# The last stage's attention scores as four products of 32 rows, issued behind the context product

**Profile.** How to read it: one execution, slowest core, us unless ns; L and a number is a source line. 1 busy time by engine, 2 the same in 40 slices (tenths; PEclk the granted TensorE clock), 3 DMA queues, 4 the chain that set the end, 5 groups by cost and what they waited for, 6 DMA issues and landing times.

```text
span 449.3 us, 10266 instructions
## 1 busy us (share of the span) xinstructions
PE 379.7 (85%) x3220; PEld 280.6 (62%) x3220; DVE 328.0 (73%) x1021; ACT 294.5 (66%) x1281; POOL 213.3 (47%) x223
## 2 busy tenths in 40 slices
PE   3459697978998879999436999999999999999972
PEld 1225363647887768888324676666777776666651
DVE  4767887985556887777642677777778777777875
ACT  3058785876235345555111699999999999999881
POOL 7947959620026667777642333333333333333323
PEclk9598796999899999999655799999999999999997
DMA  8905455300000000000000000000000000000001
GB/s 300 374 9 180 144 170 145 108 0 3 1 1 0 2 1 0 1 3 0 0 1 0 2 1 1 2 2 2 1 2 2 2 1 2 3 1 2 8 13 30
DMA packets 10901, 17.14 MB, mean 38 GB/s; under 512 B 736, under 2 KB 8032, under 8 KB 10720
## 3 DMA queue, kind: packets, MB, share of 16 engines
q1 hardware_dynamic: 10848, 16.49, 11.1%
HBM read 15.96 MB, written 0.52 MB: 37 GB/s over the span
## 4 chain that ended last, share of the span: by engine, by line
PE 42%; DVE 3%; issue 2%; POOL 2%; ACT 1%; DVEq 0%; POOLq 0%; ACTq 0%
PE ps L737 11%; PE ps L724 10%; PE ps L799 6%; PE ps L761 3%; PE ps L771 3%; PE ps L763 3%; PE ps L762 3%; PE ps L769 2%; PE ps L781 1%; POOL big_c L425 1%; PE ps L661 0%; DVE nmax L1319 0%; POOL big_b L451 0%; DVE big_a L1344 0%; DVE nmr_l L1305 0%
## 5 line engine op out<-in xcount | busy, mean ns | idle before, releaser
L961 ACT ACTIVATE big_c<-ps,nmax 128x128 f32<-128x128 f32 x384 | 135.1, 395 | 8.8 <-DVE nmax L1319 8.8
L961 ACT ACTIVATION_READ_ACCUMULATOR big_c<-ps,nmax 128x1 f32 x384 | 90.8, 237 | 0.0
L1319 DVE TENSOR_REDUCE nmax<-ps 128x4 f32<-128x512 f32 x96 | 61.8, 686 | 32.5 <-PE ps L737 32.5
L451 POOL TENSOR_TENSOR big_b<-big_a,half 128x512 f32<-128x512 f32 x48 | 49.9, 1040 | 59.4 <-DVE big_a L1344 59.4
L724 PE MATMUL ps<-ident,big_c 128*128 128x128 f32 x384 | 60.3, 280 | 0.0
L849 ACT ACTIVATE big_c<-big_a,nmax 128x128 f32<-128x128 f32 x128 | 49.6, 389 | 15.8 <-DVE nmax L1037 15.4
L737 PE MATMUL ps<-big_b,big_a 64*128 64x512 f32 x192 | 55.7, 658 | 0.0
L724 PEld LDWEIGHTS ps<-ident,big_c 128*128 128x128 f32 x384 | 42.6, 141 | 10.4 <-ACT big_c L961 10.0
L521 PE MATMUL ps<-big_b,nodesT 128*128 128x512 f32 x64 | 37.0, 695 | 14.1 <-DVE big_b L1074 14.0
L444 POOL COPY rrow<-rden 128x128 f32<-128x128 f32 x48 | 13.9, 289 | 69.2 <-DVE rden L1329 69.2
L799 PEld LDWEIGHTS ps<-big_d,v 128*32 128x32 f32 x768 | 18.1, 109 | 36.6 <-issue 36.6
(11 more groups left out here) (176 smaller groups left out, 858.5 us busy)
## 6 DMA issues: line engine op xcount, KB each, us to landing
big_a<-in_fside SPq DMA_DIRECT2D x16, 512.0 KB, 4.3
wd<-in_wd SPq DMA_DIRECT2D x6, 512.0 KB, 5.7
wb<-in_wb SPq DMA_DIRECT2D x1, 2052.0 KB, 15.0
x_all<-in_x SPq DMA_DIRECT2D x1, 512.0 KB, 3.5
ctxT<-in_ctxT SPq DMA_DIRECT2D x1, 512.0 KB, 4.3
rows<-in_rows SPq DMA_DIRECT2D x1, 512.0 KB, 5.5
out<-wb SPq DMA_DIRECT2D x8, 64.0 KB, 1.6
wa<-in_wa SPq DMA_DIRECT2D x1, 320.0 KB, 4.7
```

The source lines that it names most:

```text
L451: pool.tensor_tensor(km3[:, i % 3, :, :], qk[:, b, 1, :].unsqueeze(1).to_broadcast([E, H3 // 2, T]), half3[:, :].unsqueeze(2).to_broadcast ...
L961: act.activation(p3[:, i % 2, 4 * k + h, :], ps[:, score_bank(i) + k, 128 * h:128 * h + 128], ACT.Exp, bias=nmax3[:, i % 2, 4 * k + h:4 * ...
L1319: dve.tensor_reduce(nmax3[:, i % 2, 4 * k:4 * k + 4], ps[:, score_bank(i) + k, :].rearrange("p (h k) -> p h k", k=T), AX_X, ALU.max, negat ...
```

**Timings so far.**

| what | value |
|---|---|
| time, median of 3 runs | 451.09 us (448.5 to 452.06) |
| the profiled execution: its own time | 451.06 us |
| its span | 449.3 us |
| granted TensorE clock, mean of the span | 0.921 |
| TensorE busy | 379.7 us (85%) |
| VectorE busy | 328.0 us (73%) |
| ScalarE busy | 294.5 us (66%) |
| GpSimd busy | 213.3 us (47%) |

**Reference program.**

```python
q = ew[c, 0] * (nodes[in_q] @ We[eq] + be[eq])
k = ew[c, 1] * (nodes[in_k] @ We[ek] + be[ek])
v = ew[c, 2] * (nodes[in_v] @ We[ev] + be[ev])
# _mha(q, k, v, Wq[c], Wk[c], Wv[c], Wo[c]):
scores = jnp.einsum('bqhd,bkhd->bhqk', qh, kh) / jnp.sqrt(jnp.asarray(dh, q.dtype))
attn = jax.nn.softmax(scores, axis=-1)
ctx = jnp.einsum('bhqk,bkhd->bqhd', attn, vh).reshape(B, S, d)
o = ctx @ wo
nodes[c] = act_w[c] * o + q
```

**Patch.** The keys are now written for two heads at once per 32 rows, and an item's scores are four products of 32 rows and 256 columns. PSUM banks 0 to 5 become a ring of three pairs: an item's eight score blocks take two pairs, and its probabilities are turned into its own second pair. TensorE turns both halves of an item together, at the head of a step; the output product goes ahead of the projections, and the scores go behind the context product. VectorE's maxima go behind the scaling of the context (`ctxn`). ScalarE's order stays as it was. Branches that were never taken (`AFTER`, `EARLY`) are dropped.

```diff
@@ tiles and helpers
-        km3 = part(flat_b, 0, 3, H3 // 2, T)
+        km3 = part(flat_b, 0, 3, 2, T)
-        def score_bank(i):
-            return 0 if i <= EARLY - 3 else 2 * ((i - EARLY + 3) % 2)
+        def first_pair(i):
+            return 2 * i % 3
+        def second_pair(i):
+            return (2 * i + 1) % 3
+        def score_at(i, h):
+            pair = first_pair(i) if h < 4 else second_pair(i)
+            return 2 * pair + h // 2 % 2, 128 * (h % 2)
@@ GpSimd
+            pool.tensor_tensor(pair3[:, :], half3[:, 0:2], half3[:, 2:4], ALU.add).then_inc(s["half_ready"], 1)
...
-                        pool.wait_ge(s["d_s_ps"], 2 * (i - 2))
+                        pool.wait_ge(s["d_s_ps"], 4 * (i - 2))
                     pool.tensor_tensor(km3[:, i % 3, :, :],
-                                       qk[:, b, 1, :].unsqueeze(1).to_broadcast([E, H3 // 2, T]),
-                                       half3[:, :].unsqueeze(2).to_broadcast([E, H3 // 2, T]),
+                                       qk[:, b, 1, :].unsqueeze(1).to_broadcast([E, 2, T]),
+                                       pair3[:, :].unsqueeze(2).to_broadcast([E, 2, T]),
                                        ALU.mult).then_inc(s["d_km"], 1)
@@ TensorE
                 def turn(i, k):
-                    pe.wait_ge(s["d_exp"], 8 * i + 4 * k + 4)
-                    if i >= 1:
-                        pe.wait_ge(s["d_pT_act" if k else "d_pT_dve"], i)
+                    pe.wait_ge(s["d_exp"], 8 * i + 8)
                     for h in range(4):
-                        last = pe.transpose(ps[:, 4 + k, 128 * h:128 * h + 128], p3[:, i % 2, 4 * k + h, :],
-                                            ident[:, :])
+                        last = pe.transpose(ps[:, 2 * second_pair(i) + k, 128 * h:128 * h + 128],
+                                            p3[:, i % 2, 4 * k + h, :], ident[:, :])
...
-                def scores(i, bank, before):
+                def scores(i):
                     pe.wait_ge(s["d_km"], i + 1)
-                    if before >= 0:
-                        pe.wait_ge(s["d_exp"], 8 * before + 8)
-                    if bank:
+                    if i >= 1:
+                        pe.wait_ge(s["d_exp"], 8 * (i - 1) + 4)
+                    if i >= 2:
+                        pe.wait_ge(s["d_pT_dve"], i - 1)
+                        pe.wait_ge(s["d_pT_act"], i - 1)
+                    else:
                         pe.wait_ge(s["n_xnT"], NB)
-                    for k in range(2):
-                        pe.matmul(ps[:, bank + k, :], qk[64 * k:64 * k + 64, b, 0, :],
-                                  km3[64 * k:64 * k + 64, i % 3, :, :],
+                    for j in range(4):
+                        bank, _ = score_at(i, 2 * j)
+                        pe.matmul(ps[:, bank, 0:256], qk[32 * j:32 * j + 32, b, 0, :],
+                                  km3[32 * j:32 * j + 32, i % 3, :, :],
                                   start=True, stop=True).then_inc(s["d_s_ps"], 1)
...
                 if back is not None:
                     turn(back, 0)
+                    turn(back, 1)
...
+                if (i := at(5)) is not None:
...
+                    pe.matmul(ps[:, 6, 384:512], wo3[:, c, :], ctxn[:, i % 2, :], start=False,
+                              stop=True).then_inc(s["d_o_ps"], 1)
                 if (i := at(0)) is not None:
...
                     pe.matmul(ps[:, 6, 256:384], nodesT[:, sv, b, :], wf[:, c, 2, :], start=True,
                               stop=True).then_inc(s["d_proj_ps"], 1)
-                if (i := at(5)) is not None:
...
-                    pe.matmul(ps[:, 6, 384:512], wo3[:, c, :], ctxn[:, i % 2, :], start=False,
-                              stop=True).then_inc(s["d_o_ps"], 1)
-                if back is not None:
-                    turn(back, 1)
...
-                if (i := at(2)) is not None and not (early and step < EARLY):
-                    scores(i, score_bank(i), i - 1 if i < EARLY - 2 else i - 2)
                 if back is not None:
                     pe.wait_ge(s["d_pT_dve"], back + 1)
                     pe.wait_ge(s["d_pT_act"], back + 1)
                     pe.wait_ge(s["d_r"], back + 1)
...
                     last.then_inc(s["d_pv_ps"], 1)
+                if (i := at(2)) is not None:
+                    scores(i)
@@ ScalarE
-                        act.activation(p3[:, i % 2, 4 * k + h, :],
-                                       ps[:, score_bank(i) + k, 128 * h:128 * h + 128], ACT.Exp,
+                        bank, col = score_at(i, 4 * k + h)
+                        act.activation(p3[:, i % 2, 4 * k + h, :], ps[:, bank, col:col + 128], ACT.Exp,
...
-                    act.activation(p3T[:, 4:8, :], ps[:, 5, :], ACT.Copy).then_inc(s["d_pT_act"], 1)
+                    act.activation(p3T[:, 4:8, :], ps[:, 2 * second_pair(i) + 1, :], ACT.Copy).then_inc(s["d_pT_act"], 1)
@@ VectorE
-                if (i := at(2)) is not None and not (early and step < EARLY):
-                    maxima(i)
...
                     dve.tensor_tensor(ctxn[:, back % 2, :], ps[:, 7, 0:128], r_bc[:, back % 2, :],
                                       ALU.mult).then_inc(s["d_ctxn"], 1)
+                if (i := at(2)) is not None:
+                    for k, pair in enumerate((first_pair(i), second_pair(i))):
+                        dve.wait_ge(s["d_s_ps"], 4 * i + 2 * k + 2)
+                        dve.tensor_reduce(nmax3[:, i % 2, 4 * k:4 * k + 4].rearrange("p (j h) -> p j h", h=2),
+                                          ps[:, 2 * pair:2 * pair + 2, 0:256].rearrange("p j (h k) -> p j h k", k=T),
+                                          AX_X, ALU.max, negate=True).then_inc(s["d_max"], 1)
```

More of the change, by code:

```diff
@@ L114, in xattn_ffn_kernel @@
         half3 = sb("half3", [128, H3 // 2])
+        pair3 = sb("pair3", [128, 2])
         minus_half = sb("minus_half", [128, NB])
@@ L248, in xattn_ffn_kernel @@
         NLAG = 3
-        AFTER = {}
-        EARLY = 0
         def turn_slots(n):
@@ L340, in _ @@
                                ALU.add).then_inc(s["half_ready"], 1)
+            pool.wait_ge(s["half_ready"], 1)
+            pool.tensor_tensor(pair3[:, :], half3[:, 0:2], half3[:, 2:4], ALU.add).then_inc(s["half_ready"], 1)
             pool.wait_ge(s["a_veps"], 1)
@@ L462, in _ @@
             each_batch(attn0, 2, {NB: lambda: rstd_b(0)})
-            pool.wait_ge(s["half_ready"], 1)
+            pool.wait_ge(s["half_ready"], 2)
             for t in range(STEPS):
                 experts_attn1(t)
-                if t in AFTER:
-                    over_items(nodes, *AFTER[t])
-            over_items(nodes, EARLY, NI + 8)
+            over_items(nodes, 0, NI + 8)
         @block.tensor
@@ L753, in nodes @@
                         pe.wait_ge(s["d_node"], at(6) + 1)
+                if (i := at(5)) is not None:
+                    c, b = ITEMS[i]
+                    (sq, _, _), _ = node_sources(c)
+                    pe.wait_ge(s["f_wres"], 1)
+                    pe.matmul(ps[:, 6, 384:512], wres[:, c, :], nodesT[:, sq, b, :], start=True, stop=False)
+                    pe.wait_ge(s["d_ctxn"], i + 1)
+                    pe.matmul(ps[:, 6, 384:512], wo3[:, c, :], ctxn[:, i % 2, :], start=False,
+                              stop=True).then_inc(s["d_o_ps"], 1)
                 if (i := at(0)) is not None:
@@ L1332, in nodes @@
                         dve.wait_ge(s["d_pv_ps"], back)
-                    dve.tensor_copy(p3T[:, 0:4, :].rearrange("p h t -> p (h t)"), ps[:, 4, :]).then_inc(s["d_pT_dve"], 1)
+                    dve.tensor_copy(p3T[:, 0:4, :].rearrange("p h t -> p (h t)"),
+                                    ps[:, 2 * second_pair(back), :]).then_inc(s["d_pT_dve"], 1)
                 if (i := at(0)) is not None:
```

**Estimate beforehand.** The prediction took a loop through ScalarE, TensorE and VectorE of 4.24 us per item as the bound, 0.36 us over 3.88; times 48 items, 17 us more, so 467 us, range 454 to 480.

**Effect.** Change in run time: +5.2%.

| kernel | median | lowest to highest | runs |
|---|---|---|---|
| before | 450.46 us | 448.5 to 452.06 | 4 |
| changed | 473.61 us | 473.14 to 474.39 | 4 |

The changed kernel takes 1.0518 times the time of before (95% interval 1.0471 to 1.0565): 23 us more. The profiled execution took 473.14 us with a span of 471.4 us, at a mean granted TensorE clock of 0.924 (0.921 before).

What follows compares the result with a forecast made beforehand.

Steps and rivals of the forecast that it cites:

- The main cause: Last stage: scores now stand behind the context product, which waits for ScalarE's r_bc; before, they started 0.49 us ahead of it.
- TensorE was the limit before, and the smaller products relieve it: Last stage: TensorE busy 25.00 us of 25; score products fall from 1.13 to about 0.65 us, its need to 3.4 per item.
- The loop of 4.24 us: Last stage: exponentials, copy, r_bc, context product, scores, first maximum and handovers through three engines take 4.24 us per item, against 3.88.
- handovers: Passing between engines in the last stage's loop, claimed to take 0.1 us per item in all.
- The maxima behind VectorE's scaling of the context: Last stage, VectorE: maxima now stand behind ctxn, and the next step's first four exponentials need them; no separate size given.
- ScalarE stands still for about 0.7 us per item, and TensorE is idle too: Last stage: ScalarE was to idle about 0.7 us per item; TensorE was to idle too, with no size given.
- 48 items times 0.36 us are 17 us: Last stage: each of 48 items was to take 0.36 us more than 3.88 us, 17 us in all.
- The other side, 435 us at ScalarE's own pace of 3.55 us: Last stage: loop shorter than summed, ScalarE sets 3.55 us per item, kernel 435 us; faster by over 1% had chance 0.10.
- The smaller GpSimd product is off the path: Last stage: the smaller POOL product was claimed to be off the path; no size given.

**Why the prediction was right.**

The forecast was 467 us with a range of 454 to 480, slower with a chance of 0.82; 473.61 us against 450.46 were measured.

**The main cause.** The change puts an item's scores behind the context product of an earlier item. That product waits for `r_bc` (ScalarE's copy of the turned reciprocal row sums), and the next step's first four exponentials wait for the maxima of those scores, after which ScalarE makes its copy of the turned probabilities and the next `r_bc`. This closes a loop through ScalarE, TensorE and VectorE that an item can't be shorter than: 4.37 us against 3.88 us before, 47 times. Made alone on the kernel before, with its old products and banks, this order took 490.39 us against 449.51. Undone alone on the changed kernel, it gave 459.74 us, against 473.61 us; undone together with the other change of TensorE's order (turning both halves of an item at once, with the output product ahead of the projections), it gave 446.59 us. So the 32-row products and the bank ring aren't the cause.

**TensorE was the limit before, and the smaller products relieve it.** Right: TensorE was busy 25.00 us of 25, and the score products went from 1.13 us to 0.71 us (0.65 was forecast). What it then needs per item was put at 3.4 us, which was a little low: in the changed kernel the item's 4.37 us less the wait for `r_bc`, 0.75 us, leave 3.62, and in the kernel of 446.59 us 3.76 less 0.22 us idle leave 3.54. The Trainium skill, "TensorEngine Tiling (Array Packing)", section "Theoretical Speedup", gives up to four times for 32 rows. Here the two products of 64 rows had run side by side already, as the four did now, and the time went to 0.63 of what it was (0.71 us for 1.13), with half the columns.

**The loop of 4.24 us.** The forecast added up a loop through ScalarE, TensorE and VectorE as the shortest time of an item. The loop was named rightly and was 0.13 us short in the sum; 47 times that are 6.1 of the 6.6 us that the forecast missed by. Forecast against measured: four exponentials 1.45 and 1.39; copy to `r_bc` 0.49 and 0.47; context product 0.6 and 0.57; scores 0.65 and 0.71; first maximum 0.65 and 0.69; `r_bc` 0.3 and 0.30; and handovers 0.1 in all, where 0.14 went from `r_bc` to the context product, 0.07 from the scores to the maximum and 0.03 from the maximum to the exponential. The term that was mis-sized is the handovers, 0.24 us for 0.1. TensorE's ends are modelled in a profile, so of the scores' 0.71 us and the 0.07 behind them only the sum, 0.78, is sure. The exponentials went the other way, 0.06 us less than forecast. The two times that the forecast gives for them, 365.27 and 366.80, are in fact 1.53 us apart, not 1.45; what counts in the loop is less, as the copy starts (370.61) before the last accumulator has been read (370.72). The Trainium skill, "Perfetto Trace Analysis", section "Per-instruction lifecycle: what the profiler-reported window actually captures", says that the passing on of a semaphore lies outside the window that a record shows. The trace agrees: from the end of `r_bc` (367.01 us) to the start of the context product that waits for it (367.15) no record of this loop covers 0.14 us.

**The maxima behind VectorE's scaling of the context.** This move was told as part of the cause. It wasn't in the way: the scaling is over at 368.14 us, and the maxima start at 368.50, 0.07 us behind the scores.

**ScalarE stands still for about 0.7 us per item, and TensorE is idle too.** Measured were 0.82 us, ahead of the first exponential, and 0.75 us, ahead of the context product.

**48 items times 0.36 us are 17 us.** The count was right to one, 47 intervals; the size is 0.49 us and 23 us. That 47 intervals give the measured 23.15 us to 0.1 us is in part luck: from the first to the last `r_bc` the stage took 24.4 us more, and it began 2.2 us earlier in the profiled execution.

**The other side, 435 us at ScalarE's own pace of 3.55 us.** This was the way in which the forecast could have been wrong, with the loop shorter than summed. It did not come, and it was further off than told. The prediction named one loop, but two more lie behind it. The second runs from the last exponential through the turning of both halves, the output product, the projections, the row sums' transpose and `r_bc` to the next exponentials. With the scores put back alone, the item was still 4.08 us and the kernel 459.74 us, slower than before. With the turning split as well, and the output product behind the projections, the item came down to 3.76 us and the kernel to 446.59 us. There, as the trace reads, a third loop binds, in which the scores wait for the copy that frees their bank pair; no run tried this one. No kernel tried here reached 3.55 us per item.

**The smaller GpSimd product is off the path.** GpSimd writes the zeroed keys, now 256 columns wide. Right in the steady stretch: GpSimd idled ahead of it in every item. At the entry to the stage it may have counted: from the first such product to the first exponential 6.15 us passed instead of 6.95. The smaller scores are in this as well, 1.24 us instead of 2.08 at a granted clock of 0.50.

**What to carry to other kernels.**

An order within a step isn't judged by the busy time that it frees but by the loops that it closes: write down, for each wait between engines, who must have finished in this step before the next step may start, add up the times from each start to the next round the loop, so that the handovers are in it, and compare the sum with the busiest engine. When one loop is cut, the next longest sets the pace, so an edit that changes nothing by itself can pay once the first loop is gone: splitting the turning of the two halves took the changed kernel from 473.61 only to 471.83 us, within the noise, but from 459.74 to 446.59 us once the scores stood ahead again. A buffer ring can make such loops: the release of a buffer by one engine becomes a wait of another at a fixed place in its order, here 0.22 us of TensorE's time per item in the fastest kernel.

**What the runs showed of the hardware.**

The cost of the score products, side by side in different row groups, did not halve with their columns. At the full clock level (granted 1.00) two products of 64 rows and 512 columns took 1.13 us, and four of 32 rows and 256 columns 0.71 us. At the half level (granted 0.50, at the entry to the stage) they took 2.08 and 1.24 us. TensorE's ends are modelled in a profile, and starts are surer. At the full level the product that follows started 1.06 us behind the first of the two, in the kernel before, and 0.64 us behind the first of the four, in the kernel of 446.59 us; at the half level 2.01 and 1.17 us. So the halved columns saved 0.42 us, and 0.84 at the half level, just double. If columns cost in proportion, which is an estimate from two shapes that differ in their rows and number too, 0.22 us are left that don't go with the columns, and 0.33 us at the half level. VectorE, which waits for the results, started 1.16 and 0.74 us behind the scores at the full level, 0.1 us later than the next product.

The Trainium skill, "TensorEngine Tiling (Array Packing)", section "Gotcha 1: PSUM Pressure", says that different row tiles can't use one PSUM bank at the same time. All kernels here keep them in banks of their own, so that no run shows it. With four row tiles an item's scores fill four banks, two pairs of the ring of three.
